# A three-layer token model: gathers and the first scan preparation move into the tree products

**Profiler page.** The page is one execution under the profiler, slowest core; times in us unless marked ns, Lnnn a source line. Parts: engine busy times, 40 slices in busy tenths (PEclk is TensorE's granted clock), DMA queues, the critical chain, the costliest instruction groups (busy, mean ns, idle before and its releaser), DMA issues. The chain is left out here.

```text
span 800.1 us, 11394 instructions
## 1 busy us (share of the span) xinstructions
PE 542.2 (68%) x3843; PEld 304.8 (38%) x3843; DVE 524.0 (65%) x771; ACT 284.7 (36%) x519; POOL 372.8 (47%) x451
## 2 busy tenths in 40 slices
PE   5985788834630499999204266685678876698887
PEld 2444687412210388888201121232223223144442
DVE  4144477786572288888122499769988899946553
ACT  0122323332310144444114273273354442246552
POOL 2024213235666233332378887845756655553300
PEclk9995677868765599999755595585775776579999
DMA  6312581000000801101310201001100100000001
GB/s 153 87 48 78 204 307 20 1 6 21 23 22 24 171 2 33 33 0 33 82 30 16 73 7 44 23 1 31 27 0 20 38 1 1 0 1 1 20 19 38
DMA packets 42964, 34.79 MB, mean 43 GB/s; under 512 B 29473, under 2 KB 37989, under 8 KB 42928
## 3 DMA queue, kind: packets, MB, share of 16 engines
q1 hardware_dynamic: 37904, 26.74, 12.8%
q0 software_dynamic: 5024, 7.59, 3.5%
HBM read 19.23 MB, written 11.07 MB: 38 GB/s over the span
## 5 line engine op out<-in xcount | busy, mean ns | idle before, releaser
L621 POOL TENSOR_TENSOR rows<-rear 128x736 f32<-128x736 f32 x64 | 113.5, 1779 | 81.2 <-PE ps L1051 51.0
L1060 PE MATMUL ps<-front,mid 96*128 96x512 bf16 (+1 forms) x256 | 78.7, 423 | 54.3 <-DVE rear L1967 47.4
L1998 DVE TENSOR_TENSOR_SCAN rear<-ps,rear 128x736 f32<-128x736 f32 x64 | 107.5, 1680 | 8.7 <-ACT ps L1441 7.5
L1826 DVE TENSOR_TENSOR mid<-ps,mid 128x768 f32<-128x768 f32 x80 | 72.6, 950 | 24.5 <-PE ps L901 24.5
L541 POOL DMA_INDIRECT front<-y_dram,sli x56 | 59.9, 1070 | 31.4 <-DMA y_dram<-front 16.3
L501 POOL DMA_INDIRECT sorted_dram<-rows,sli x56 | 55.7, 994 | 38.2 <-issue 15.8
L1967 DVE TENSOR_TENSOR rear<-ps,rear 128x736 f32<-128x736 f32 x64 | 59.0, 922 | 17.6 <-PE ps L1060 13.8
L1441 ACT ACTIVATE ps<-ps,mid 128x736 f32<-128x736 f32 x64 | 54.2, 846 | 45.2 <-PE ps L1060 44.5
L1060 PEld LDWEIGHTS ps<-front,mid 96*128 96x128 bf16 x256 | 24.2, 116 | 110.1 <-issue 86.2
L917 PE MATMUL ps<-mid 128*64 128x128 f32 x960 | 60.2, 276 | 0.0
L509 POOL COPY mid<-front 128x54 f32 (+1 forms) x80 | 18.4, 230 | 79.0 <-PE ps L890 72.1
(11 more groups left out here) (301 smaller groups left out, 1106.8 us busy)
## 6 DMA issues: line engine op xcount, KB each, us to landing
rear<-in_tree SPq DMA_DIRECT2D x1, 6144.0 KB, 20.3
front<-rear SPq DMA_DIRECT2D x48, 92.0 KB, 2.1
sorted_dram<-rear POOLq DMA_DIRECT2D x1, 3280.0 KB, 12.6
front<-sorted_dram SPq DMA_DIRECT2D x4, 820.0 KB, 8.9
y_dram<-front SPq DMA_DIRECT2D x4, 640.0 KB, 4.4
mid<-in_x SPq DMA_DIRECT2D x8, 187.5 KB, 3.9
mid<-in_x SPq DMA_DIRECT2D x8, 187.2 KB, 4.1
xi_dram<-xn SPq DMA_DIRECT2D x8, 183.8 KB, 2.1
```

What stands on the lines that cost most here:

```text
L621: pool.tensor_tensor(hc[:, n % 4, :], hs[:, n % 2, :], crep[:, n // 8 % 2, :], ALU.mult).then_inc(hc_pool, 1)
L1060: last = pe.matmul(wide_ps[:, base + lo:base + hi], sel, stk[:, q % 2, lane // 4, k * SW + lo:k * SW + hi], start=True, stop=True)
L1826: dve.tensor_tensor(zz[:, 2 * p + i, :].rearrange("p (c t) -> p c t", c=CH), ps[:, 2 * i:2 * i + 2, :].rearrange("p a c -> p (a c)")[:, 0: ...
L1998: dve.tensor_tensor_scan(hs[:, n % 2, :], decay(n), xdb[:, n % 2, :], 0.0, ALU.mult, ALU.add).then_inc(scan_vec, 1)
```

**Old kernel.**

| what | value |
|---|---|
| time, median of 3 runs (lowest to highest) | 804.74 us (800.21 to 805.74) |
| the profiled execution: its own time, its span | 802.01 us, 800.1 us |
| TensorE, VectorE, ScalarE, GpSimd busy, share of the span | 68%, 65%, 36%, 47% |
| tree products, stretch 340 to 360 us: TensorE, VectorE, ScalarE, GpSimd busy of 20 us | 20.00, 17.01, 8.76, 6.07 |
| the same, stretch 360 to 380 us | 20.00, 17.41, 8.70, 5.21 |
| behind the products, stretch 400 to 420 us | 0.00, 4.76, 2.17, 15.91 |
| the same, stretch 420 to 440 us | 9.66, 4.60, 9.46, 16.11 |
| the same, stretch 440 to 460 us | 5.62, 9.18, 5.92, 16.45 |
| granted TensorE clock, share of full speed, 280 to 380 us, 400 to 460 us, 460 to 480 us | 1.00, 0.50, 0.93 |
| stores of 640 KB to `y_dram`, issue to landing | 4.4 us |
| last result copied out of PSUM | 387.02 us, 0.28 us long |

**Reference program.**

```python
h = conv(x)                                    # 16 taps, 750 -> 735 tokens
h = h + linear_attention(layernorm(h))
# tree: each token walks down 8 levels by the sign of a score, one node in each
u = layernorm(h)
for i in range(8):
    score = u @ w1[node] + b1[node]
    out += (u @ w2[node] + b2[node]) * gelu(abs(score))
    node = 2 * node + (score > 0) + 1
h = h + out
# selective scan over the 735 tokens, 64 channels x 16 states
u = layernorm(h)
delta = softplus(u @ Wd.T + bd); Bt = u @ WB.T; Ct = u @ WC.T
s = exp(delta * A) * s + (u * delta) * Bt      # y = sum over states of s * Ct
h = h + y + u * Dp
h = h + moe(layernorm(h))                      # 8 experts, the best two of each token
```

**Patch.**

- The results are written over the loaded pages (`ys` is a part of `rt`), and stored in pieces of 44, 12, 12 and 12 pages. The gathers of pair q wait only for the pieces up to its own, and the first scan weights and selectors are loaded earlier.
- The doubling of a tile goes from GpSimd (four copies for a pair of pages) to ScalarE (two activations).
- The turn back of a result uses the free half of its own PSUM bank instead of a bank of its own, and bank 7 is left to the scan's preparation.
- The last eight page pairs are unrolled on TensorE, ScalarE and VectorE; between them stand the first pair's layer norm, its turn and the two products for the softplus. Behind them the second pair's layer norm begins before the first pair's delta.
- The buffers of the first preparation lie in the scattered rows and elsewhere, so that they don't overlap with the tree's.

```diff
@@ -156,9 +157,14 @@
...
 GB = SPAN + 1
-SEG = 4
-SEGT = NT // SEG
 PAIRS = NT // 2
+LOAD_AT = [0, 8, 32, 56, NT]
+STORE_AT = [0, 44, 56, 68, NT]
+assert all((2 * (q + 1) * S + PRE * (TILE - 1)) // TILE <= STORE_AT[q + 1] for q in range(B // 2))
+DVE_PREP_AT = {33: "centre", 35: "norm", 37: "turn"}
+ACT_PREP_AT = {32: "scale", 35: "centre", 38: "xt0", 39: "xt1", 40: "z0", 41: "z1"}
+PE_PREP_AT = {38: "xt0", 39: "xt1", 40: "z0", 41: "z1"}
+LOOPED = 32
...
@@ -228,21 +234,17 @@
         take = front()
-        rt = take([128, NT, ROW]); ys = take([128, NT, D])
+        rt = take([128, NT, ROW]); ys = rt[:, :, 0:D]
+        yg = take([P, BT, D]); stk_even = take([96, 4, 2 * SW], BF16)
...
@@ -401,30 +416,29 @@
-            for n in range(SEG):
-                sp.wait_ge(scattered, 16 * BT)
-                sp.dma_start(rt[:, n * SEGT:(n + 1) * SEGT, :],
-                             sorted_dram.ap().rearrange("(g p) w -> p g w", p=128)[:, n * SEGT:(n + 1) * SEGT, :]
-                             ).then_inc(sorted_in[n], 16)
-            for n in range(SEG):
-                sp.wait_ge(y_act, (n + 1) * SEGT // 2)
-                sp.dma_start(y_dram.ap().rearrange("(g p) w -> p g w", p=128)[:, n * SEGT:(n + 1) * SEGT, :],
-                             ys[:, n * SEGT:(n + 1) * SEGT, :]).then_inc(y_out, 16)
-
-            sp.wait_ge(y_act, PAIRS)
-            sp.wait_ge(y_out, 16 * SEG)
-            for dst, src in ((asc, ssm_a), (wb, ssm_b), (wc, ssm_c), (wdt, ssm_dt), (bdc, ssm_bd), (dsc, ssm_d),
-                             (sely, sel_y), (mor, moe_r), (mo1, moe_1), (mb1, moe_b1), (mo2, moe_2), (mb2, moe_b2)):
+            sp.wait_ge(scattered, 16 * BT)
+            for n, (lo, hi) in enumerate(zip(LOAD_AT, LOAD_AT[1:])):
+                sp.dma_start(rt[:, lo:hi, :], sorted_dram.ap().rearrange("(g p) w -> p g w", p=128)[:, lo:hi, :]).then_inc(sorted_in[n], 16)
+            sp.wait_ge(t_tab, len(TABLE))
+            for dst, src in ((asc, ssm_a), (wb, ssm_b), (wc, ssm_c), (wdt, ssm_dt), (bdc, ssm_bd), (dsc, ssm_d), (sely, sel_y)):
                 sp.dma_start(dst, src).then_inc(s_sw, 16)
+            for n, (lo, hi) in enumerate(zip(STORE_AT, STORE_AT[1:])):
+                sp.wait_ge(y_act, hi // 2)
+                sp.dma_start(y_dram.ap().rearrange("(g p) d -> p g d", p=128)[:, lo:hi, :], ys[:, lo:hi, :]).then_inc(y_out[n], 16)
+
+            for n in range(4):
+                sp.wait_ge(y_out[n], 16)
+            for dst, src in ((mor, moe_r), (mo1, moe_1), (mb1, moe_b1), (mo2, moe_2), (mb2, moe_b2)):
+                sp.dma_start(dst, src).then_inc(s_mw, 16)
...
@@ -501,20 +515,6 @@
...
-            def double(t, p):
-
-                wait(pool, turn_pe, t - 1)
-                for i in range(2):
-                    g, u = t * 2 + i, 2 * p + i
-                    pool.tensor_copy(ws[:, u, :].rearrange("p (a w) -> p a w", a=NPARTS),
-                                     rt[:, g, D:ROW].unsqueeze(1).broadcast_to([128, NPARTS, WS]))
-                    pool.tensor_copy(xx[:, u, :].rearrange("p (a d) -> p a d", a=2),
-                                     rt[:, g, 0:D].unsqueeze(1).broadcast_to([128, 2, D])).then_inc(xx_pool, 1)
-
-            pool.wait_ge(t_tab, len(TABLE))
-            for n in range(SEG):
-                pool.wait_ge(sorted_in[n], 16)
-                pairs(pool, n * SEGT // 2, (n + 1) * SEGT // 2, double)
             def rstd_scan(q):
...
@@ -524,32 +524,34 @@
-            pool.wait_ge(y_out, 16 * SEG)
-            pool.wait_ge(y_act, PAIRS)
             def gather(i):
-                pool.indirect_dma_start(out=yg[:, i, :], out_offset=None, in_=y_dram[:, :],
-                                        in_offset=bass.IndirectOffsetOnAxis(ap=sli[:, i:i + 1], axis=0)).then_inc(gathered[i // J], 16)
-
+                pool.indirect_dma_start(out=yg[:, i, :], out_offset=None, in_=y_dram[0:TILE * STORE_AT[i // SPAN + 1], :],
+                                        in_offset=bass.IndirectOffsetOnAxis(ap=sli[:, i:i + 1], axis=0)).then_inc(gathered[i // SPAN], 16)
+
+            pool.wait_ge(t_tab, len(TABLE))
+            pool.dma_start(seld, sel_d).then_inc(s_sel, 16)
             for i in range(FIRST_GATHERS):
+                if i % SPAN == 0:
+                    pool.wait_ge(y_out[i // SPAN], 16)
                 gather(i)
-                if i == 16:
-                    pool.dma_start(seld, sel_d).then_inc(s_sel, 16)
-                    pool.dma_start(sele, sel_e).then_inc(s_sel, 16)
-                if i == 19:
+                if i == 22:
                     rstd_scan(0)
...
                     rstd_scan(1)
+            pool.dma_start(sele, sel_e).then_inc(s_sel, 16)
...
@@ -921,9 +924,8 @@
...
                 wait(pe, yb_act, t + 1)
-                wait(pe, y_act, t)
                 pe.sem_inc(gate)
-                pe.transpose(ps[:, 7, 0:TILE], yb[:, p, :], idm[:, :]).then_inc(back_y, 1)
+                pe.transpose(ps[:, 4 + p, TILE:2 * TILE], yb[:, p, :], idm[:, :]).then_inc(back_y, 1)
...
@@ -1057,18 +1060,21 @@
-            pe.wait_ge(y_act, PAIRS)
-            pe.wait_ge(s_sw, 16 * 12)
-            pe.wait_ge(sset, 1)
-            for name in SCP:
-                bank_turn(name, 0)
+            for t in range(LOOPED, PAIRS + 2):
+                steps(t, t % 2)
+                if t == min(PE_PREP_AT):
+                    pe.wait_ge(s_sw, 16 * 7)
+                    pe.wait_ge(sset, 3)
+                if t in PE_PREP_AT:
+                    bank_turn(PE_PREP_AT[t], 0)
+            pe.wait_ge(sset, 4)
             for name in REP:
...
             bank_turn("xt0", 1)
-            pe.wait_ge(s_sel, 32)
+            pe.wait_ge(s_sel, 16)
             pe.wait_ge(stk_in[0], 16 * 3)
...
@@ -1307,6 +1313,15 @@
...
+            def double(t, p):
+
+                wait(act, turn_pe, t - 1)
+                pages = bass.ds(t * 2, 2)
+                act.activation(ws[:, 2 * p:2 * p + 2, :].bitcast(BF16).rearrange("p g (a w) -> p g a w", a=NPARTS),
+                               rt[:, pages, D:ROW].bitcast(BF16).unsqueeze(2).broadcast_to([128, 2, NPARTS, 2 * WS]), ACT.Copy).then_inc(xx_act, 1)
+                act.activation(xx[:, 2 * p:2 * p + 2, :].rearrange("p g (a d) -> p g a d", a=2),
+                               rt[:, pages, 0:D].unsqueeze(2).broadcast_to([128, 2, 2, D]), ACT.Copy).then_inc(xx_act, 1)
+
...
@@ -1322,10 +1337,12 @@
...
                 wait(act, back_y, t + 1)
-                act.activation(ys[:, bass.ds(t * 2, 2), :], ps[:, 7, 0:TILE].rearrange("p (a d) -> p a d", a=2), ACT.Copy).then_inc(y_act, 1)
+                act.activation(ys[:, bass.ds(t * 2, 2), :], ps[:, 4 + p, TILE:2 * TILE].rearrange("p (a d) -> p a d", a=2), ACT.Copy).then_inc(y_act, 1)
...
                 static = isinstance(t, int)
+                if not static or t < PAIRS - 2:
+                    double(t + 2, p)
                 if not static or t >= 2:
...
@@ -1334,18 +1351,24 @@
...
             act.wait_ge(t_tab, len(TABLE))
+            act.wait_ge(sorted_in[0], 16)
+            for t in range(2):
+                double(t, t)
             turned(0, 0)
-            pairs(act, 0, PAIRS - 2, steps, peeled=4)
-            for t in range(PAIRS - 2, PAIRS + 2):
-                steps(t, t % 2)
+            at = 0
+            for n in range(1, 4):
+                border = LOAD_AT[n] // 2 - 2
+                pairs(act, at, border, steps)
+                act.wait_ge(sorted_in[n], 16)
+                at = border
+            pairs(act, at, LOOPED, steps)
...
                 u = q % 2
+                if part == "scale":
+                    act.wait_ge(s_sw, 16 * 7)
+                    act.activation(asc, asc, ACT.Exp).then_inc(sset, 1)
                 if part == "centre":
-                    if q == 0:
-                        act.wait_ge(s_sw, 16 * 12)
-                        act.wait_ge(sset, 1)
-                        act.activation(asc, asc, ACT.Exp).then_inc(sset, 1)
                     act.wait_ge(ln_vec[2], after("centred", q, LN_SCAN))
...
@@ -1423,15 +1446,19 @@
...
-            for part in ("centre", "xt0", "xt1", "z0", "z1", "exp", "log"):
-                prepare(0, part)
+            for t in range(LOOPED, PAIRS + 2):
+                steps(t, t % 2)
+                if t in ACT_PREP_AT:
+                    prepare(0, ACT_PREP_AT[t])
+            prepare(0, "exp")
+            prepare(0, "log")
+            prepare(1, "centre")
             read_weights(0, "bl")
...
             read_weights(0, "cr")
-            prepare(1, "centre")
             prepare(1, "xt0")
...
@@ -1827,15 +1854,17 @@
...
-            def two_pairs(turn):
+            def two_pairs(turn, between=None):
                 four = dve.value_load(packed[0:1, bass.ds(turn, 1)], min_val=0, max_val=PRE ** 4 - 1)
                 product(turn * 2, 0, (four % PRE, four // PRE % PRE))
+                if between:
+                    prepare(0, between)
```

(118 more changed lines are left out.)

2 lines of the change are left out of this document (removed).

**Forecast.** It took GpSimd's queue of gathers to bound the kernel between tree products and scan. Scan at 420 us saves 40, doubling costs 0 to 4; its sum was 804.7 - 41 = 764 us, range 752 to 779.

**After the run.** New time over old: 0.9376, so faster.

| | before | after |
|---|---|---|
| median of the timed runs (lowest to highest) | 802.48 us (799.97 to 805.74) | 753.44 us (750.49 to 755.79) |
| the profiled execution: its own time, its span | 802.01 us, 800.1 us | 752.30 us, 750.4 us |
| first page product | 272.0 us | 269.3 us |
| first gather of results | 392.0 us | 343.8 us |
| first scan | 460.0 us | 413.8 us |

The time before is the median of four executions now, where three gave 804.74 us. The ratio of the times is 0.9376, 95% interval 0.9342 to 0.9409: 49 us less. Of the spans' 49.7 us, 46.2 lie ahead of the first scan, 2.8 in the scan's loop and 0.7 behind it.

The account below looks back on a forecast made before the run.

Parts of the forecast that it names:

- What binds: Between tree products and scan: GpSimd's queue of gathers sets the first scan at 459.97 us; after the change both paths end together.
- The gathers' start: GpSimd's first gathers start behind page pair 21 instead of 39, 49 us earlier; the larger store lands 5.3 us later: near 348 us.
- The 68 us behind the first gather: From first gather to first scan: the same 68 us as before, scan at 416 us, or 420 with the variance wait.
- predicted wait of 4 us for the first variance: GpSimd probably waits some 4 us, as VectorE computes the first variance only behind pair 35.
- The tail of the products: Last page pairs, now with the first layer norm: 8 us allowed, tree end 395 instead of 387 us, scan reached at 413 to 418.
- The doubling on ScalarE: In each page pair: two activations of about 0.75 us nearly fit ScalarE's idle 0.71 us; cost 0 to 4 us in all.
- the ring of TensorE and ScalarE: Slower case, page pairs: doubling adds 1.1 us per pair, 44 over 40, and gathers slow beside VectorE's copies; about 815 us, chance 0.02.
- Scan and experts: From the first scan on: work unchanged; TensorE's clock may move the end by several microseconds either way.

**Why the time fell by 49 us and not by 41.**

**The main cause** is that GpSimd's gathers of the tree's results start beside the page products instead of behind them: the first at 343.8 us instead of 392.0. With the gathers held behind the last store, and the preparation behind the products, the kernel took 797.35 us; with the gathers alone let go early, 764.35; with the preparation put inside the products too, 753.44. So 33 of the 49 us are the gathers' start, 11 the preparation, and the other 5 (3 to 7 by the interval of that ratio) what else was changed (a first load of 8 instead of 20 pages and the doubling on ScalarE among it). Counted from first page product to first scan, the same steps are 33.9, 7.8 and 1.8 us. The rest of the 11 us lies behind the first scan and stays unexplained, as told below. The two gains need one another in this order: no preparation can go inside the products before its gathers are there. And the gathers' start alone can't give all: with the preparation behind the products, GpSimd's queue stood idle for 9.68 us until VectorE had the second variance, and the scan waited for TensorE's spread of the split parts.

**The forecast in numbers.** The prediction took 41 us off, though its own steps, from 460 to 420 us for the first scan, give 40. The first scan came at 413.8 us: 4.5 us earlier by the gathers' start and 2 us by what follows it. Another 3.5 us were gained behind the first scan, where the prediction put no gain into its sum.

**What binds: right.** The prediction said that GpSimd's queue of 41 gathers and two reciprocal roots sets the scan's start before the change, and that afterwards the queue and the preparation end about together. The queue still ends last: VectorE waits 5.63 us for the second root. Held back by 7.35 us, the queue moved the first scan by 6.7 us; with the second root put four gathers earlier, the scan came 2.9 us earlier, counted from the first product. The 3 us of the earlier root don't show in the time of the kernel (751.70 against 753.44 us, within the spread of either).

**The gathers' start: the step that was mis-sized.** Predicted were 348 us, 44 us earlier; measured were 343.8, 48.2 us earlier. Two things were missed. The first load of pages shrank from 20 to 8, and the products started at 269.3 instead of 272.0 us. The timelines from the issue of the four loads to the first doubling, before and after:

```profile
263.05 9.16 SPq L415 DMA_DIRECT2D front<-sorted_dram  x4
268.49 0.23 POOL L509 COPY mid<-front 128x54 f32<-128x54 f32 x1 [6.78 <-DMA front<-sorted_dram]
```
```profile
262.34 8.79 SPq L430 DMA_DIRECT2D front<-sorted_dram  x4
266.02 0.38 ACT L1320 ACTIVATE mid<-front 128x216 bf16<-128x216 bf16 x1 [33.32 <-DMA front<-sorted_dram]
```

5.4 us became 3.7; most of the other 1 us lies ahead of the load, where runs differ. With the same small first load but gathers and preparation behind the products, the first product came at 272.1 us, so this 1 us can't be counted for the change. And the store of 44 pages didn't take 4.4 us times 44/20, or 9.7, but 7.9. In the list of transfers after the change (KB each, median us from issue to landing):

```profile
y_dram<-front SPq DMA_DIRECT2D x1, 1408.0 KB, 7.9
y_dram<-front SPq DMA_DIRECT2D x3, 384.0 KB, 3.2
```

Through these two sizes a store costs about 1.4 us and 4.7 us more for each 1024 KB, which gives the 4.4 us of 640 KB as well; scaling the whole duration charged the fixed part more than twice. The Trainium skill, in "DMA: Bandwidth & Descriptors", section "Anatomy of one DMA — SWDGE (gpsimd) path", splits a transfer likewise into a fixed time of about 2.0 us and one that goes with the bytes. It is stated for GpSimd's transfers, while these stores are SyncE's; the fixed part of 1.4 us here is of that kind, the slope of some 220 KB for each us is about half of the 436 stated there, and the rows here decide.

**The 68 us behind the first gather: nearly kept.** The predicted wait of 4 us for the first variance was 0.49 us. In its place, twelve of the gathers ahead of the second root took 1.04 to 2.35 us instead of their usual 0.96, 5.7 us together; some 3 us of such delays were in the 68 already. Two loads of selectors, which had cost the queue 1.2 us among the gathers, now stand outside it. It took 70.0 us in all; the prediction had 72.

**The tail of the products: about right in size, wrong in its starting point.** The prediction gave 8 us for the preparation inside the products and an end at 395 us. Against the kernel with the preparation behind, the products took 6.5 us longer (115.3 against 108.8 us from first to last). The last result came at 389.3, since the products began 2.7 us earlier and ran up to 2.5 us shorter (108.8 against 111.3 us). That both paths end together was true to 3 us: with the second root four gathers earlier, the scan's first input waited 3.82 us for the spread of the copied parts. The prediction's 413 to 418 us for this path aren't worked out from a row.

**The doubling on ScalarE: right, at the cheap end.** The two activations take 0.39 and 0.40 us and lie in the gap of 0.71 us that ScalarE had in each pair. The feared slowdown of the ring of TensorE and ScalarE, 1.1 us in every pair and 815 us in all, neither of them worked out from a row, didn't come: a pair took 2.72 us, before 2.73, and with the doubling moved but gathers and preparation left behind the products, these took 110.4 us, before 111.3.

**Scan and experts: open.** The prediction left their work alike and allowed several microseconds for TensorE's clock there. They took 336.6 us from the first scan in the profiled execution, 340.1 before. With the preparation behind the products they took 340.1, with the earlier root 340.4, with the third pair held back 341.5. No rows explain why the changed kernel's own profile had 3.5 us less: the mean granted clock of its scan loop was 0.68, of the others 0.65 to 0.67, which points where the prediction pointed but doesn't show it, and these 3.5 of the profiles' 49.7 us stay unexplained. That they fell to the changed kernel's side may be luck.

**What to carry to other kernels.**

When a queue of many small dependent transfers ends last, ask which of its inputs are ready first, and let each wait only for the part that bounds it: here a bound on pages allowed the first 14 of 56 gathers to leave after 22 of 40 pairs, and the queue began 48 us earlier. Then ask what ends last once the queue is early: here it was the preparation, until it went inside the products too. Free the queue's engine first; the doubling fitted into a gap of another engine that the timeline of one pair had shown. Scale a transfer from two sizes and not from one, and look for a smaller first load in the diff, as it moves everything behind it (here by some 1.7 us).

**What the runs showed of the hardware.**

Gathers issued by GpSimd take 0.96 us and keep this beside most of VectorE's page work, products that read PSUM among it. Where they begin within a VectorE operation with two operands in SBUF, they take up to 2.4 times as long. The gather at 394.71 us began 0.13 us ahead of such an operation and took 0.97 us. GpSimd and VectorE of the changed kernel:

```profile
366.75 1.09 DVE L1889 SCALAR_TENSOR_TENSOR xc<-mu,h 105x896 f32<-105x896 f32 x1
366.93 2.31 POOL L541 DMA_INDIRECT front<-y_dram,sli  x1 [0.30 <-issue]
...
369.54 1.28 POOL L541 DMA_INDIRECT front<-y_dram,sli  x1 [0.30 <-issue]
370.05 0.66 DVE L1848 COPY mid<-rear 128x416 f32 x2
...
379.77 1.08 DVE L1898 TENSOR_TENSOR mid<-xc,rs 105x896 f32<-105x896 f32 x1
379.93 2.35 POOL L541 DMA_INDIRECT front<-y_dram,sli  x1 [0.30 <-issue]
...
394.71 0.97 POOL L541 DMA_INDIRECT front<-y_dram,sli  x1 [0.30 <-issue]
394.84 0.92 DVE L1906 SCALAR_TENSOR_TENSOR rows<-mid 128x736 f32<-128x736 f32 x1 [3.83 <-ACT mid L1397]
395.80 0.92 DVE L1908 TENSOR_TENSOR rows<-rows 128x736 f32<-128x736 f32 x1
395.98 1.59 POOL L541 DMA_INDIRECT front<-y_dram,sli  x1 [0.31 <-issue]
...
400.65 1.76 DVE L2006 TENSOR_TENSOR rows<-mid,rows 128x736 bf16<-128x736 f32 x2
400.92 1.51 POOL L541 DMA_INDIRECT front<-y_dram,sli  x1 [0.30 <-issue]
```

The longest, of 2.31 and 2.35 us, began beside the centring (366.75 us) and the turn (379.77 us) of the first layer norm, and still ran when VectorE began the two copies that follow each of them (367.75, 380.77 us). One gather, of 1.28 us, was delayed with no such operation beside it, only the two copies from 370.05 us, so these long ones aren't shown to be the work of the two operands alone. The Trainium skill says in "SBUF — State Buffer", section "SBUF: two separate sides", that VectorE and GpSimd share a port pair by an exclusive lock, taken by VectorE operations with two SBUF inputs against a GpSimd instruction that reads SBUF, among others. The rows agree that such operations delay a gather (1.59 us beside the one at 395.80 us); they don't show the lock itself. By how much depends on where the gather begins, and in the queue up to the second root all delays came to 5.7 us.
